# Two selective scans: VectorE instead of GpSimd makes one of three du x B products in part of the steps

### Which function is being tuned?

```python
delta = jax.nn.softplus(delta + delta_bias[None, :, :, None])
def step(h, inp):
    ut, dt, Bt, Ct = inp
    dA = jnp.exp(dt[..., None] * A[None])
    h = dA * h + (dt * ut)[..., None] * Bt[:, :, None, :]
    y = jnp.einsum('bkdn,bkn->bkd', h, Ct)
    return (h, y)
```

### Which lines change?

SPARED is a set of steps: 1, 3, 5, ... of 16 in the first scan, and those with s % 4 in (0, 1, 2), 9 of 12, in the second. In these steps state 14 is made as the 13 others are: TensorE spreads B in psB and VectorE multiplies it by du, into one of the two slots of b. In the other steps GpSimd makes it as before. The counts of the semaphores and the loads of brow follow. The state's slot in b is now set by the round of 14 states rather than 13, and the special slot for state 15 is gone.

```diff
--- before.py
+++ after.py
@@ -349,11 +349,19 @@
     ON_POOL = (5, 9, 14)
     MADE_AT = (11, 14, 18)
     NP = len(ON_POOL)
-    ND = N - NP
     FORE = 2
-    B_SLOT = {n: r % BB for r, n in enumerate(n for n in range(N) if n not in ON_POOL)}
-    B_SLOT[N - 1] = 1
-
+    SPARED = [s for s in range(S) if s % 4 in ((1, 3) if halves == 4 else (0, 1, 2))]
+    B_SLOT = {n: r % BB for r, n in enumerate(n for n in range(N) if n not in ON_POOL[:2])}
+
+    def by_pool(i):
+
+        s, n = i // N, i % N
+        return n in ON_POOL and not (n == ON_POOL[-1] and s in SPARED)
+
+    DVE_BEFORE = [0]
+    for i in range(I):
+        DVE_BEFORE.append(DVE_BEFORE[-1] + (not by_pool(i)))
+    ND, NPT = DVE_BEFORE[-1], I - DVE_BEFORE[-1]
     PROJECT, TO_X, ABS, EXP, RELU, ADD1, SUB1, LN = 5, 4, 5, 5, 7, 6, 6, 7
     REST, LOG, DT, DU = 6, 7, 8, 9
     PARAMS, TAKE, BEGIN_Y = 2, 5, 16
@@ -366,7 +374,19 @@
 
     def on_dve(i):
 
-        return i // N * ND + i % N - sum(m < i % N for m in ON_POOL)
+        return i // I * ND + DVE_BEFORE[i % I]
+
+    def on_pool(i):
+
+        return i - on_dve(i)
+
+    def first_with(x):
+
+        return min(m for m in range(S) if by_pool(m * N + ON_POOL[x]))
+
+    def rows_before(s, x):
+
+        return sum(by_pool(m * N + ON_POOL[x]) for m in range(s))
 
     def p_before(i):
 
@@ -375,9 +395,10 @@
 
     def b_before(i):
 
-        n = i % N
-        same = [m for m in B_SLOT if B_SLOT[m] == B_SLOT[n]]
-        return i - n + max((m for m in same if m < n), default=max(same) - N)
+        m = i - 1
+        while by_pool(m % I) or B_SLOT[m % N] != B_SLOT[i % N]:
+            m -= 1
+        return m
 
     def made_at(i):
 
@@ -534,11 +555,13 @@
                         load_c(g, i + CB)
                     elif nxt:
                         load_c(nxt[0], i + CB - I)
-                    if n in ON_POOL:
-                        if s + 1 < S:
-                            load_brow(g, s + 1, ON_POOL.index(n))
+                    if by_pool(i):
+                        x = ON_POOL.index(n)
+                        later = [m for m in range(s + 1, S) if by_pool(m * N + n)]
+                        if later:
+                            load_brow(g, later[0], x)
                         elif nxt:
-                            load_brow(nxt[0], 0, ON_POOL.index(n))
+                            load_brow(nxt[0], first_with(x), x)
                     if n == FETCH_R and (s + 2 < S or nxt):
 
                         sp.wait_ge(dt_mm, START + t * S + s + 1)
@@ -552,7 +575,7 @@
                         load_params(nxt[1])
                     if n == FETCH_B and (s + 2 < S or nxt):
 
-                        sp.wait_ge(b_spread, START + (t * S + s + 1) * ND)
+                        sp.wait_ge(b_spread, START + t * ND + on_dve(s * N + N))
                         if s + 2 < S:
                             load_Bt(g, s + 2)
                         else:
@@ -573,7 +596,7 @@
             for m in range(PIECES):
                 load_u(0, 0, m)
             for x in range(NP):
-                load_brow(0, 0, x)
+                load_brow(0, first_with(x), x)
             for i in range(CB):
                 load_c(0, i)
             load_rt(0, 1)
@@ -597,7 +620,7 @@
                 pe.wait_ge(rt_loaded[s % 2], START + 16 * (t * (S // 2) + s // 2 + 1))
                 if s == 0:
                     pe.wait_ge(params_loaded, START + 32 * (t + 1))
-                pe.wait_ge(b_made, START + (t * S + s - 1) * ND + on_dve(PROJECT))
+                pe.wait_ge(b_made, START + t * ND + on_dve(s * N - N + PROJECT))
                 for x, y in BANKS:
                     r = rt[:, s % 2, x:y]
                     if r_rows:
@@ -608,7 +631,7 @@
             def spread_b(t, i, last=False):
                 s, n = i // N, i % N
 
-                pe.wait_ge(b_made, START + t * S * ND + on_dve(i))
+                pe.wait_ge(b_made, START + t * ND + on_dve(i))
                 if n == PROJECT + 1 and not (last and s == S - 1):
 
                     pe.wait_ge(x_made, START + t * S + s + 2)
@@ -633,7 +656,7 @@
             def ahead_of(t, i, last=False):
 
                 s, n = i // N, i % N
-                if n not in ON_POOL:
+                if not by_pool(i):
                     spread_b(t, i, last)
                 if n == PROJECT:
                     if s + 1 < S:
@@ -766,7 +789,7 @@
                     nc.gpsimd.tensor_tensor(dt[:, s % 2, :], xdt[:], e[:], ALU.add).then_inc(dt_made, 1)
                 if n == DU:
                     pool.wait_ge(dt_made, START + i + 1)
-                    pool.wait_ge(b_made, START + (i - 1) * ND)
+                    pool.wait_ge(b_made, START + t * ND + on_dve(s * N - N))
                     if s == 0:
                         pool.wait_ge(u_loaded, START + per_tile * (t + 1))
                     k, c = s // halves, s % halves
@@ -777,7 +800,7 @@
 
                 i = t * S + s
                 pool.wait_ge(du_made, START + i + 1)
-                pool.wait_ge(brow_loaded[x], START + per_row * (i + 1))
+                pool.wait_ge(brow_loaded[x], START + per_row * (t * rows_before(S, x) + rows_before(s, x) + 1))
                 nc.gpsimd.tensor_tensor(brow[:, x, :], du[:, s % 2, :], brow[:, x, :], ALU.mult).then_inc(bp_made, 1)
 
             def tile(t, last):
@@ -793,7 +816,8 @@
                         step_sizes(*nxt, n)
                     for made, x in made_at(i):
                         if made < S:
-                            times_b(t, made, x)
+                            if by_pool(made * N + ON_POOL[x]):
+                                times_b(t, made, x)
                         elif not last:
                             times_b(t + 1, 0, x)
 
@@ -824,19 +848,19 @@
                 s = i // N
                 if i % N == 0:
                     dve.wait_ge(du_made, START + t * S + s + 1)
-                dve.wait_ge(b_spread, START + t * S * ND + on_dve(i) + 1)
+                dve.wait_ge(b_spread, START + t * ND + on_dve(i) + 1)
                 dve.wait_ge(h_made, START + t * I + b_before(i) + 1)
                 nc.vector.tensor_tensor(b[:, B_SLOT[i % N], :], du[:, s % 2, :], psB[:, 0:C], ALU.mult).then_inc(b_made, 1)
 
             def scan(t, i):
                 s, n = i // N, i % N
-                if n in ON_POOL:
+                if by_pool(i):
                     x = ON_POOL.index(n)
                     operand = brow[:, x, :]
-                    dve.wait_ge(bp_made, START + (t * S + s) * NP + x + 1)
+                    dve.wait_ge(bp_made, START + t * NPT + on_pool(i) + 1)
                 else:
                     operand = b[:, B_SLOT[n], :]
-                    dve.wait_ge(b_made, START + t * S * ND + on_dve(i) + 1)
+                    dve.wait_ge(b_made, START + t * ND + on_dve(i) + 1)
                 dve.wait_ge(a_made, START + t * I + i + 1)
 
                 dve.wait_ge(p_made, START + t * I + i - N + 1)
@@ -860,7 +884,7 @@
                     s, n = i // N, i % N
                     nxt = (t, s + 1) if s + 1 < S else None if last else (t + 1, 0)
                     scan(t, i)
-                    if (n + FORE) % N not in ON_POOL:
+                    if not by_pool((i + FORE) % I):
                         if i + FORE < I:
                             times_b(t, i + FORE)
                         elif not last:
```

### Where does the old version spend its time?

The page is one execution under the profiler, slowest core; times in us unless marked ns, Lnnn a source line. Parts: engine busy times, 40 slices in busy tenths (PEclk is TensorE's granted clock), DMA queues, the critical chain, the costliest instruction groups (busy, mean ns, idle before and its releaser), DMA issues. The chain is left out here.

```text
span 15564.8 us, 152765 instructions
## 1 busy us (share of the span) xinstructions
PE 11089.6 (71%) x35656; PEld 5567.7 (36%) x35656; DVE 12225.2 (79%) x11212; ACT 6948.6 (45%) x8851; POOL 10825.2 (70%) x5782
## 2 busy tenths in 40 slices
PE   6537777777777777766677777777777777668466
PEld 3322222222222222243333333333333334366355
DVE  2339999999999999644799999999999997242355
ACT  6544444444444444424444445444444444213144
POOL 0019999999999999200699999999999995004100
PEclk6769999999989999767899999999999999758755
DMA  3337777777777787532566666666666665343411
GB/s 103 100 96 190 191 195 190 196 190 196 190 196 190 190 198 190 151 102 66 151 187 187 189 187 186 187 187 188 189 187 187 187 188 165 82 137 90 101 52 46
DMA packets 1051902, 2482.60 MB, mean 160 GB/s; under 512 B 290401, under 2 KB 388969, under 8 KB 1033649
## 3 DMA queue, kind: packets, MB, share of 16 engines
q1 hardware_dynamic: 1051057, 2473.45, 58.9%
HBM read 2234.19 MB, written 238.73 MB: 159 GB/s over the span
## 5 line engine op out<-in xcount | busy, mean ns | idle before, releaser
L791 POOL TENSOR_TENSOR l1s_p<-l1s_h,l1s_c 128x704 f32<-128x704 f32 x2304 | 3821.0, 1689 | 121.3 <-PE l1s_psY L630 105.1
L791 POOL TENSOR_TENSOR l0s_p<-l0s_h,l0s_c 128x1024 f32<-128x1024 f32 x1536 | 3578.5, 2349 | 81.9 <-PE l0s_psY L630 75.5
L630 PE MATMUL l1s_psY<-l1s_p,l1s_ident 128*128 128x512 f32 (+1 forms) x9216 | 3446.5, 509 | 98.8 <-DVE l1s_yacc L855 89.3
L630 PE MATMUL l0s_psY<-l0s_p,l0s_ident 128*128 128x512 f32 x6144 | 3194.7, 654 | 118.2 <-DVE l0s_yacc L855 108.3
L722 ACT ACTIVATE l1s_a<-l1s_dt,l1s_A 128x704 f32<-128x704 f32 x2304 | 1955.2, 849 | 2526.8 <-DVE l1s_h L844 2520.5
L722 ACT ACTIVATE l0s_a<-l0s_dt,l0s_A 128x1024 f32<-128x1024 f32 x1536 | 1713.5, 1116 | 2538.4 <-DVE l0s_h L844 2524.6
L630 PEld LDWEIGHTS l1s_psY<-l1s_p,l1s_ident 128*128 128x128 f32 x9216 | 1743.8, 208 | 1667.5 <-issue 1405.1
L844 DVE TENSOR_TENSOR_SCAN l0s_h<-l0s_a,l0s_h,l0s_b 128x1024 f32<-128x1024 f32 x936 | 2173.3, 2342 | 0.0
L844 DVE TENSOR_TENSOR_SCAN l1s_h<-l1s_a,l1s_h,l1s_b 128x704 f32<-128x704 f32 x1248 | 2064.2, 1673 | 0.0
L630 PEld LDWEIGHTS l0s_psY<-l0s_p,l0s_ident 128*128 128x128 f32 x6144 | 1262.3, 209 | 1539.9 <-issue 1254.8
L829 DVE TENSOR_TENSOR l1s_b<-l1s_du,l1s_psB 128x704 f32<-128x704 f32 x1872 | 1625.4, 868 | 191.0 <-PE l1s_psB L620 151.0
(11 more groups left out here) (312 smaller groups left out, 15748.8 us busy)
## 6 DMA issues: line engine op xcount, KB each, us to landing
l1s_c<-bc SPq DMA_DIRECT2D x2304, 352.0 KB, 3.7
l0s_c<-bc SPq DMA_DIRECT2D x3072, 256.0 KB, 4.3
l1s_brow<-bc SPq DMA_DIRECT2D x432, 352.0 KB, 4.9
l0s_brow<-bc SPq DMA_DIRECT2D x576, 256.0 KB, 5.3
signs<-l0a_sg SPq DMA_DIRECT2D x32, 768.0 KB, 9.8
l0b_S<-signs SPq DMA_DIRECT2D x16, 1536.0 KB, 12.4
a<-l2b_A SPq DMA_DIRECT2D x16, 1536.0 KB
l2c_A<-a SPq DMA_DIRECT2D x32, 768.0 KB, 11.2
```

What stands on the lines that cost most here:

```text
L630: mm = nc.tensor.matmul(psY[:, x:y], ident[:], p[:, n % PB, x:y], start=(n == 0), stop=(n == N - 1))
L791: nc.gpsimd.tensor_tensor(p[:, n % PB, :], h[:, n, :], c_[:, i % CB, :], ALU.mult).then_inc(p_made, 1)
```

### How fast was the old version?

| | |
|---|---|
| median of 3 runs | 15,584.98 us (15,567.19 to 15,589.65) |
| the profiled execution's own time | 15,566.66 us |
| its span | 15,564.8 us |
| VectorE (DVE) busy | 12,225.2 us, 79% |
| GpSimd (POOL) busy | 10,825.2 us, 70% |
| TensorE (PE) busy | 11,089.6 us, 71% |
| ScalarE (ACT) busy | 6,948.6 us, 45% |
| GpSimd du x B, line 781, first scan | 288 of 2,350 ns |
| GpSimd du x B, line 781, second scan | 432 of 1,690 ns |

### What was predicted before the run?

It took VectorE as the path, with GpSimd just behind. To 15,585 us it added 134 for VectorE's products and took off 30 for waits, giving 15,689; it predicted 15,690 us, range 15,590 to 15,740.

### What happened to the run time?

Run time stayed within half a per cent, up by 0.23%.

Over 13 executions of each the changed kernel took 15,615.22 us in the median (15,601.39 to 15,623.12), the kernel before 15,579.78 (15,560.18 to 15,592.63). The ratio is 1.0023, 95% interval 1.0015 to 1.0032: 35 us slower, where 105 us were forecast. (Against the 19 executions of the kernel before that were made beside the experiments, 15,574.64 us in the median, it is 41 us.) The profiled execution has a span of 15,603.2 us, 38 more than before.

A forecast was written before the change was run, and what follows sets the result against it.

The forecast's parts named there:

- the sum: Whole kernel: 15,585 us, plus 134 us for VectorE's added products, minus 30 us of waits, gives 15,689 us.
- The waits say otherwise: Stretches inside the scans: VectorE is the path, waiting 89.8 and 109.6 us for psB, only 5.0 and 6.8 for du.
- almost all: VectorE in the two stretches: nearly all its idle time is waiting for B's spread in psB, 89.8 and 109.6 us.
- The strongest counter-case: Mid-tile: GpSimd bounds, its lateness passed through TensorE; 170 of 200 us returned gives about 15,540 us; faster by over 0.2%: 0.15.
- The products' price: VectorE in both scans: 48 added products at 1.1 us and 108 at 0.75 us after overlap, 134 us.
- waits for psB and du that go away: VectorE: du waits, and psB waits from TensorE standing at GpSimd's late product, disappear, some 30 us off.
- The relief of GpSimd: GpSimd in both scans: 156 products fewer, about 295 us that mostly turn into waiting.

### Why was the prediction wrong?

It forecast 15,690 us from 15,585: slower by 105 us, chance 0.72. The kernel became slower, but by 35 us (15,579.78 to 15,615.22; ratio 1.0023, 1.0015 to 1.0032). The direction was right, and the sum lacked a term of some 100 us; a second error, a price about 30 us too low, went the other way and hid part of the first.

- **The main cause.** The change adds 145 us of products to VectorE (48 at 1.20 us, 108 at 0.87), and at the same time VectorE's TENSOR_SCALAR for the next tile's parameters, once a tile, shrinks from 60.2 + 83.0 = 143.2 us to 22.5 + 15.0 = 37.5 us. 105.7 us of the added work are paid by it: VectorE's busy time over the whole run rose by only 45.6 us (12,225.2 to 12,270.8). With the parameters' operations moved to GpSimd in both kernels, which takes this stand of VectorE away, the same change cost 136.5 us (15,456.54 to 15,593.07) in place of 35, and VectorE's busy time rose by 152.6 us.
- **Why TENSOR_SCALAR was long.** It needs 0.2 us, and before the change took up to 12.73 us: it started at 5,422.30 and ended at 5,435.03, at the end of a run of GpSimd operations without a gap (5,434.98). VectorE, the faster of the two in the middle of a tile, won a lead, and at the end of the tile stood still until GpSimd had worked off what it had. So GpSimd did set the pace before, through a line that counts as VectorE's busy time. With GpSimd relieved and nothing added to VectorE, TENSOR_SCALAR fell by 91.2 us and the kernel's time by 118. The Trainium skill, in SBUF — State Buffer, Who interferes with whom, has `tensor_scalar` and `copy` among the operations of VectorE that can contend for the port pair that it shares with GpSimd: whichever of the two starts first gets the pair for its whole instruction, and the other is fully blocked. It has `tensor_reduce` among those that never contend on this chip. The traces agree: TENSOR_SCALAR was held up in 16 of 18 executions, and a TENSOR_REDUCE alone in that place took 155 ns in the mean. If the pair went to VectorE as soon as the instruction that held it ended, the block would have ended with the one then running, after 1.16 us (5,421.10 + 2.36 - 5,422.30), an estimate; it took 12.73 us, over five more instructions of GpSimd, and the measurement decides.
- **The step that failed.** "The waits say otherwise": the prediction read VectorE as the path since it waited directly for GpSimd's du only 5.0 and 6.8 us in a stretch of 4,500 us of the first scan and one of 4,000 us of the second, and took its busy time as work. It looked for GpSimd's lateness in waits alone. (The waits for psB, "almost all" of VectorE's idle time, were 82% and 78% of it.) The 10,030 ns mean of a 128x64 TENSOR_SCALAR stood in the trace, 50 times the 196 ns of its fastest execution. The strongest counter-case that it named had the right engine and the wrong carrier: it would have had lateness passed on through TensorE's spreads, 170 us of it (which by its own terms gives 15,549 us and not 15,540); VectorE's waits for those spreads fell by 26 us over the whole run (254.4 to 228.0), and by 21 us with GpSimd relieved alone.
- **The products' price was set too low.** The forecast had 134 us (1.1 us and 0.75 us each, after overlap) and took off 30 us for waits for psB and du that go away: 104 us in all. With the parameters' operations on GpSimd in both kernels it was 136.5 us: 152.6 us more busy time of VectorE, and 22.3 us less idle time in the profiled executions. So the waits were about right and the work was some 20 us dearer; that 136.5 is close to 134 is chance, as the one has the waits in it and the other not. What made the work dearer than 1.1 and 0.75 us each was not looked into.
- **The relief of GpSimd was worth nothing on top.** It became waiting, as forecast: its waits for TensorE to add up its products in psY went from 180.6 to 387.8 us, and those for VectorE's states from 22.4 to 116.8. With VectorE's products added but GpSimd still making all of its own, the kernel took 15,616.31 us, against 15,615.22 with the relief, and TENSOR_SCALAR was 47.6 us. A VectorE slowed by its own added work lets GpSimd catch up; which of the two closes the gap does not matter. The relief alone, with the products left out, gave 118 us (15,456.46 against 15,574.64), where in the profiled executions TENSOR_SCALAR was 91.2 us shorter and the idle time before the products 33.6 us; other waits grew a little.

So the two engines were near balance before, GpSimd the slower, mainly by what VectorE lost at each tile's end (143 us over 18 executions). With GpSimd relieved alone 118 us were to be had (15,574.64 to 15,456.46); with VectorE's products put on top of that, 158.8 us were lost again (15,456.46 to 15,615.22). The balance went past its middle to VectorE, and the difference, 41 us against the same executions of the kernel before, is what the change lost.

### What carries over to other kernels?

Before reading busy share, divide each group's mean by its fastest execution or its size: a small operation that takes microseconds may hide a wait, and who ends when it ends tells for whom. When two engines are nearly balanced, compare the price of the moved work with the whole gap between them, counting such hidden waits, and move less than the gap; here work that cost VectorE 159 us was moved for a gap of 118 us. The cheapest gain was not in the balance at all: keeping the blocked operation off VectorE gave the kernel before 118 us as well. That was measured with a factor of 0.4 in place of the limit of 80; with the limit itself made by GpSimd it was not run.

### What did the runs show of the hardware?

- A VectorE TENSOR_SCALAR on 128x64 fp32 in SBUF took 196 ns when GpSimd was idle and up to 12.73 us while GpSimd ran SBUF operations back to back. In that execution it was not let in between five consecutive ends and starts of GpSimd operations, and ended within 0.1 us of the end of the run. Of the 64 executions over 1 us in the four kernels that have it on VectorE, 63 ended so. In the other one, with VectorE's products added and GpSimd not relieved, it ended between two operations of a run that went on, and a COPY of 128x4 right behind it took 2.32 us in place of 0.15. What lets it in there is open.
- Products with psB in PSUM and TENSOR_REDUCE kept their times beside the same GpSimd operations. In the first scan before the change 1,230 products ran wholly beside GpSimd's work and took 1,201 ns in the mean, and 11 that ran while GpSimd was idle took the same. TENSOR_REDUCE took at most 157 ns with GpSimd 99.3% and 99.5% busy. Scans with one operand in PSUM took 2,342 ns beside it (906 of them) and 2,328 without (10).
